# An attention and FFN block on one core: VectorE's normalisations of tile 3 ahead of its row maxima, rope's rotated half in SBUF, the FFN's first layer norm in the last batch

### What does this kernel compute?

```python
q_c = _rms_norm(x @ wq_down.T, q_norm_w)                       # 192 wide
q_nope = (q_c @ wq_up.T).reshape(bs, seq_len, NH, D_NOPE)
q_pe = (q_c @ wq_rope.T).reshape(bs, seq_len, NH, D_ROPE)
kv_c = _rms_norm(x @ wkv_down.T, kv_norm_w)                    # 64 wide
...
q_pe = _apply_rope(q_pe, cos, sin)
k_rope_shared = _apply_rope(k_rope_shared, cos, sin)
...
scores = jnp.einsum('bqhd,bkhd->bhqk', q, k) * scale
scores = jnp.where(causal[None, None], scores, -jnp.inf)
probs = jax.nn.softmax(scores, axis=-1)
out = jnp.einsum('bhqk,bkhd->bqhd', probs, v)
...
x = x + attention(_layernorm(x))
x = x + ffn(_layernorm(x))
x = x + recurrence(_layernorm(x))
x = x + ffn(_layernorm(x))
```

### What does the change do?

VectorE's two normalisations of a tile-3 unit (heads 2 and 3) move from behind the first row maximum to a place ahead of it. Rope writes the rotated half to a new SBUF tile `q_rot` and no longer back into the PSUM bank; the next unit's `q_up` then waits for rope's third operation, not its fourth. The layer norm ahead of the FFN of batch 0, with its transposes, moves from the third batch (five steps in each of units 4 to 7, transposes in 9 and 10) to the last one (two steps in each of units 4 to 13, transposes in 14 and 15). On ScalarE the squares for the RMS norms leave the copy of the down projection for the unit behind it, the scaling of the queries is cut in two (units 10 and 11), and these copies stand behind the normalisation of head 0, not ahead of it.

```diff
 TOKEN_AT = (0, 2, 3, 8, 10)
-NORM_AT = (1, 4, 5, 9, 11)
+NORM_AT = (1, 9)
...
-    u, m = (s, b + 1) if s < UNITS + 4 else (s - UNITS, BATCH if nb is None else nb + 1)
-    return (u, m) if m < BATCH else (-1, None)
+    u, m = (s, b + 1) if s < UNITS + 4 else (s - UNITS, BATCH + 1 if nb is None else nb + 1)
+    return (u, m) if m <= BATCH else (-1, None)
...
         q_tok = r2("q_tok", [P, 2, G, P], F32)
+        q_rot = r2("q_rot", [P, G, ROPE], F32)
         qt_hi = r2("qt_hi", [P, 2, G, P], F32R)
...
                 nc.scalar.copy(cd[:, t, :], down_bank(b, t)[:, 0:DOWN]).then_inc(dp_cp, 1)
+
+            def mean_squares(b, t):
                 act.wait_ge(dp_cp, b * TB + t + 1)
-
                 for k, (c0, c1) in enumerate(((0, QR), (QR, QR + KR))):
...
-            def query_scale(b):
+            def query_scale(b, k):
                 act.wait_ge(rms_ref, (RSQRT + 1) * (b + 1))
-                for t in range(TB):
+                for t in (2 * k, 2 * k + 1):
                     nc.scalar.activation(cd[:, t, 0:QR], cd[:, t, 0:QR], ACT.Copy, scale=rms_r[:, 2 * t:2 * t + 1])\
...
                 do(out_high, s - 5)
+                u, m = ahead(s, b, nb)
+                if 5 <= u <= 8 and m < BATCH:
+                    mean_squares(m, u - 5)
                 do(exp, s - 3, 2)
...
                 u, m = ahead(s, b, nb)
-                if 4 <= u <= 7:
-                    down_copy(m, u - 4)
-                if u in (9, 10):
-                    act_xt_part(m + 1, u - 9, bank[1])
-                if u == 11:
-                    query_scale(m)
-                if 12 <= u <= 14:
-                    feature_high(m, u - 12)
                 do(normalise, s - 3, 0)
+                if m == BATCH:
+                    if u in (14, 15):
+                        act_xt_part(m, u - 14, bank[1])
+                else:
+                    if 4 <= u <= 7:
+                        down_copy(m, u - 4)
+                    if u in (9, 10) and m + 1 < BATCH:
+                        act_xt_part(m + 1, u - 9, bank[1])
+                    if 12 <= u <= 14:
+                        feature_high(m, u - 12)
                 do(normalise, s - 3, 1)
                 do(pt_high, s - 4, 2)
+                if u in (10, 11) and m < BATCH:
+                    query_scale(m, u - 10)
...
             down_copy(0, 0)
+            mean_squares(0, 0)
             down_copy(0, 1)
+            mean_squares(0, 1)
             act.wait_ge(const_in, 16 * 7)
...
             down_copy(0, 2)
+            mean_squares(0, 2)
             down_copy(0, 3)
+            mean_squares(0, 3)
             act_tasks(act, N0 + 1, W0)
...
                 q, raw = q_tok[:, n % 2, :, KR:P], heads(bank[0])[:, :, KR:P]
-                turned = heads(bank[0])[:, :, 0:KR]
                 cs = cos2[:, i:i + 1, :].to_broadcast([P, G, ROPE])
...
                 free_after(dve, q_rope, k)
-                nc.vector.tensor_tensor(turned[:, :, 0:half], raw[:, :, half:ROPE], s0, ALU.mult).then_inc(q_rope, 1)
-                nc.vector.tensor_tensor(turned[:, :, half:ROPE], raw[:, :, 0:half], s1, ALU.mult).then_inc(q_rope, 1)
+                nc.vector.tensor_tensor(q_rot[:, :, 0:half], raw[:, :, half:ROPE], s0, ALU.mult).then_inc(q_rope, 1)
+                nc.vector.tensor_tensor(q_rot[:, :, half:ROPE], raw[:, :, 0:half], s1, ALU.mult).then_inc(q_rope, 1)
                 dve.wait_ge(q_rope, k + 3)
-                nc.vector.tensor_tensor(q, turned, q, ALU.add).then_inc(q_rope, 1)
+                nc.vector.tensor_tensor(q, q, q_rot[:, :, :], ALU.add).then_inc(q_rope, 1)
...
+                    if m == BATCH:
+                        if 4 <= u <= 13 and k in NORM_AT:
+                            if u == 4 and k == NORM_AT[0]:
+
+                                dve.wait_ge(x_add, 1 + TB)
+                            ln_step(len(NORM_AT) * (u - 4) + NORM_AT.index(k), BATCH, 0)
+                        return
                     if 4 <= u <= 7 and m + 1 < BATCH and k == 5:
                         at_norm(m + 1, u - 4)
-                    if 4 <= u <= 7 and m + 1 == BATCH and k in NORM_AT:
-                        if u == 4 and k == NORM_AT[0]:
-
-                            dve.wait_ge(x_add, 1 + TB)
-                        ln_step(len(NORM_AT) * (u - 4) + NORM_AT.index(k), BATCH, 0)
                     if 8 <= u <= 11 and k in TOKEN_AT:
...
                 do(recip, s - 3, 1)
+                do(normalise, s - 3, 2)
+                do(normalise, s - 3, 3)
                 between(3)
                 do(row_max, s - 2, 0)
-                if u in (9, 10):
-                    dve_xt_part(m + 1, u - 9, bank[1])
-                if 12 <= u <= 14:
-                    feature_low(m, u - 12)
+                if m == BATCH:
+                    if u in (14, 15):
+                        dve_xt_part(m, u - 14, bank[1])
+                else:
+                    if u in (9, 10) and m + 1 < BATCH:
+                        dve_xt_part(m + 1, u - 9, bank[1])
+                    if 12 <= u <= 14:
+                        feature_low(m, u - 12)
                 between(4)
-                do(normalise, s - 3, 2)
                 between(5)
-                do(normalise, s - 3, 3)
                 between(6)
...
                 do(out_low, s - 4)
-                if u == 19:
+                if u == 19 and m < BATCH:
                     split_values(m)
...
                 pe.wait_ge(qa_cp, 1 + b * UNITS + n)
-                free_after(pe, q_rope, 4 * (b * UNITS + n))
+                free_after(pe, q_rope, 4 * (b * UNITS + n) - 1)
                 if n == 0:
...
                 u, m = ahead(s, b, nb)
-                if 5 <= u <= 8:
-                    pe.wait_ge(dp_cp, m * TB + u - 4)
-                if u in (10, 11):
-                    pe.wait_ge(xt_lo_s, 2 * (m + 1) + u - 9)
-                if 13 <= u <= 15:
-                    pe.wait_ge(at_lo, 3 * m + u - 12)
+                if m == BATCH:
+                    if u in (15, 16):
+                        pe.wait_ge(xt_lo_s, 2 * m + u - 14)
+                else:
+                    if 5 <= u <= 8:
+                        pe.wait_ge(dp_cp, m * TB + u - 4)
+                    if u in (10, 11) and m + 1 < BATCH:
+                        pe.wait_ge(xt_lo_s, 2 * (m + 1) + u - 9)
+                    if 13 <= u <= 15:
+                        pe.wait_ge(at_lo, 3 * m + u - 12)
                 do(q_transpose, s - 2)
...
                 do(p_transpose, s - 4, 1)
-                if 4 <= u <= 7 or u in (9, 10) or 12 <= u <= 14:
-
-                    pe.wait_ge(qt_lo_s, 1 + b * UNITS + s - 1)
-                if 4 <= u <= 7:
-                    if u == 4:
-                        wait_xt(pe, m)
-                    down(m, u - 4)
-                if u in (9, 10):
-                    pe_xt_part(m + 1, u - 9, bank[1])
-                if 12 <= u <= 14:
-                    if u == 12:
-                        pe.wait_ge(tok_q, TB * m)
-                        pe.wait_ge(tok, token_count(m, 12))
-                    to_features(m, u - 12)
+                if m == BATCH:
+                    if u in (14, 15):
+                        pe.wait_ge(qt_lo_s, 1 + b * UNITS + s - 1)
+                        pe_xt_part(m, u - 14, bank[1])
+                else:
+                    if 4 <= u <= 7 or u in (9, 10) or 12 <= u <= 14:
+
+                        pe.wait_ge(qt_lo_s, 1 + b * UNITS + s - 1)
+                    if 4 <= u <= 7:
+                        if u == 4:
+                            wait_xt(pe, m)
+                        down(m, u - 4)
+                    if u in (9, 10) and m + 1 < BATCH:
+                        pe_xt_part(m + 1, u - 9, bank[1])
+                    if 12 <= u <= 14:
+                        if u == 12:
+                            pe.wait_ge(tok_q, TB * m)
+                            pe.wait_ge(tok, token_count(m, 12))
+                        to_features(m, u - 12)
                 do(project, s - 6)
```

### Where does the old version spend its time?

One profiled execution on the slowest core, in us unless ns is written; L12 is line 12 of the kernel. 1 busy time (PEld: TensorE's weight loads), 2 busy tenths in 40 slices (PEclk: granted clock), 3 DMA queues, 4 the chain that ended last, 5 costly groups with the idle time before them and its releaser, 6 DMA issues.

```text
span 840.5 us, 15154 instructions
## 1 busy us (share of the span) xinstructions
PE 754.4 (90%) x4556; PEld 645.4 (77%) x4556; DVE 671.4 (80%) x2204; ACT 613.0 (73%) x1512; POOL 459.1 (55%) x388
## 2 busy tenths in 40 slices
PE   4757888989888999888999899998998999999998
PEld 3646777877877877777887788886787797887987
DVE  3677898898889898899889888896775878778643
ACT  3455999987899987788998799996536674765232
POOL 0599999999999999999999998000000000000000
PEclk9797999999999999999999999999999999999999
DMA  9800000000000000000000100000000000000000
GB/s 241 269 0 2 1 1 2 1 1 1 2 1 2 2 1 1 2 2 1 2 1 2 38 2 1 2 1 2 1 1 1 1 1 1 1 1 26 26 26 26
DMA packets 15377, 14.54 MB, mean 17 GB/s; under 512 B 5792, under 2 KB 14432, under 8 KB 15040
## 3 DMA queue, kind: packets, MB, share of 16 engines
q1 hardware_dynamic: 13792, 11.41, 4.8%
q0 software_dynamic: 624, 2.12, 0.8%
q10 hardware_dynamic: 880, 0.04, 0.1%
HBM read 11.46 MB, written 2.10 MB: 16 GB/s over the span
## 4 chain that ended last, share of the span: by engine, by line
PE 60%; DVE 17%; issue 11%; ACT 11%; DMA 0%; DVEq 0%; ACTq 0%; SPq 0%
PE bank L628 11%; PE bank L630 11%; PE bank L629 11%; PE bank L1515 6%; ACT prob L838 4%; DVE pt_lo L1169 2%; PE bank L1542 2%; PE bank L1544 2%; PE bank L1529 2%; PE bank L1478 2%; PE bank L1532 2%; ACT prob L818 2%; DVE bias_m L1116 1%; ACT pt_hi L847 1%; PE bank L593 1%
## 5 line engine op out<-in xcount | busy, mean ns | idle before, releaser
L759 POOL TENSOR_SCALAR hot<-raw_gu,lut 128x352 f32<-128x352 int32 x120 | 177.2, 1477 | 12.2
L765 POOL TENSOR_TENSOR total<-total,hot 128x352 f32<-128x352 f32 (+1 forms) x168 | 158.2, 941 | 14.0
L1116 DVE CUSTOM_DVE_ANT_0 bank<-bank,mask 128x128 f32<-128x128 f32 (+3 forms) x256 | 126.1, 495 | 40.4 <-issue 39.5
L818 ACT ACTIVATE prob<-bank,bias_m 128x128 f32<-128x128 f32 (+3 forms) x256 | 136.3, 532 | 22.4 <-DVE bias_m L1116 22.2
L1515 PE MATMUL bank<-ident,prob 128*128 128x128 f32 x640 | 99.1, 278 | 23.3 <-ACT prob L838 15.3
L1169 DVE TENSOR_TENSOR pt_lo<-bank,pt_hi 128x512 fp32r<-128x512 f32 x160 | 109.0, 682 | 8.8 <-ACT pt_hi L847 8.3
L847 ACT CAST pt_hi<-bank 128x512 fp32r<-128x512 f32 x160 | 93.9, 588 | 25.2 <-PE bank L1515 16.8
L838 ACT ACTIVATE prob<-prob,rden 128x128 f32<-128x128 f32 (+3 forms) x224 | 105.9, 540 | 1.8 <-DVE rden L1152 1.2
L1515 PEld LDWEIGHTS bank<-ident,prob 128*128 128x128 f32 x640 | 73.2, 140 | 41.1 <-ACT prob L838 24.6
L759 POOL TENSOR_SCALAR hot<-raw_dn,lut 128x352 f32<-128x352 int32 (+1 forms) x60 | 86.8, 1446 | 6.1
L628 PE MATMUL bank<-kt_hi,qt_hi 128*128 128x128 f32 (+3 forms) x256 | 87.1, 340 | 3.1 <-ACT qt_hi L830 1.7
(11 more groups left out here) (208 smaller groups left out, 2084.7 us busy)
## 6 DMA issues: line engine op xcount, KB each, us to landing
x<-in_L_attn_a_x_dram SPq DMA_DIRECT2D x4, 512.0 KB, 7.3
wo_nat<-in_L_attn_a_wo_dram SPq DMA_DIRECT2D x1, 2048.0 KB, 13.6
out_dram<-x SPq DMA_DIRECT2D x16, 128.0 KB, 1.8
wqu<-in_L_attn_a_wq_up_dram SPq DMA_DIRECT2D x2, 768.0 KB, 8.7
wqr<-in_L_attn_a_wq_rope_dram SPq DMA_DIRECT2D x4, 192.0 KB, 7.6
raw_dn<-in_L_ffn_down_idx_dram POOLq DMA_DIRECT2D x1, 688.0 KB, 10.7
raw_gu<-in_L_ffn_gate_idx_dram POOLq DMA_DIRECT2D x1, 640.0 KB, 7.6
raw_gu<-in_L_ffn_up_idx_dram POOLq DMA_DIRECT2D x1, 640.0 KB, 8.1
```

Source lines behind the costliest of these rows:

```text
L759: nc.gpsimd.tensor_scalar((hot if v else total)[:, 0:n], raw[:, c:c + n], float(v), lut[:, v:v + 1], ALU.is_equal, ALU.mult).then_inc(lut_ ...
L765: nc.gpsimd.tensor_tensor(dst, total[:, 0:n], hot[:, 0:n], ALU.add).then_inc(lut_sum, 1)
L818: nc.scalar.activation(prob[:, n % 2, h, 0:w], bank[2 + h % 2][:, 0:w], ACT.Exp, bias=bias_m[:, n % 2, h:h + 1], scale=-1.0, accum_out=den ...
L1116: nc.vector.tensor_tensor_reduce(out=bank[2 + h % 2][:, 0:w], in0=bank[2 + h % 2][:, 0:w], in1=mask[:, TB * P - w:TB * P], scale=1.0, scal ...
```

### What were the times without the change?

| | before |
|---|---|
| time, median of 3 runs | 840.8 us (840.79 to 841.89) |
| the profiled execution | 842.3 us, span 840.5 us |
| mean granted TensorE clock | 0.986 |
| TensorE matmul busy | 754.4 us (90%) |
| VectorE busy | 671.4 us (80%) |
| ScalarE busy | 613.0 us (73%) |
| GpSimd busy | 459.1 us (55%) |

### What was expected?

The prediction took TensorE to set the pace through attention while still idling, with VectorE close behind. Terms of minus 5, 3, 1 and zero gave 840.8 - 9 = about 832 us, range 821 to 842.

### Faster or slower?

Run time went down by 1.1%.

The kernel went from 840.79 us (median of 4 runs, 838.84 to 841.89) to 831.22 us (median of 4 runs, 830.57 to 832.42); the ratio is 0.989 with a 95% interval of 0.9868 to 0.9913. All of it lies in the attention part: VectorE's last addition of an attention output to x starts at 575.8 us for 587.3 before.

The account below looks back on a forecast made before the run.

Parts of the forecast that it names:

- Rope: TensorE's next-unit projection stops waiting for VectorE's last addition, 11.0 us of waits in all; half counted, minus 5 us.
- Tile 3: Two VectorE normalisations per unit fill its 10.6 us idle ahead of the 512-wide row maxima; a third counted, minus 3 us.
- a way to a slower time: Delayed first row maximum holds up ScalarE's exponentials, about 12 us, eating all gains, near 844 us; chance of slower 0.12.
- ScalarE's order: On ScalarE, squares moved to the next unit and query scaling cut in two: put at zero.
- The layer norm: Same work leaves batch 2, where TensorE idles, for a batch with no next one to prepare: minus 1 us.

### Why the time came out as forecast, and three of the four terms did not

**The main cause.** TensorE's projection of the next unit's queries had to wait until rope, on VectorE, had read the projection's PSUM bank for the last time. Rope used that bank as scratch, so its fourth operation was the last reader; with the scratch in SBUF the third one is. That part of the change alone took the kernel from 842.3 to 829.1 us (ratio 0.986). With the scratch in SBUF but the wait left on the fourth operation it took 850.5 us (ratio 1.011), so it is the earlier release that gains, not the place of the data. The place has a price of its own: 842.1 to 850.5 us. Before, the weight load for the projection starts just behind the addition's end (L1136, timeline of the kernel before; start, us):

```profile
282.02 0.29 DVE L1134 TENSOR_TENSOR bank<-bank,sin 128x128 f32<-128x128 f32 x1
...
282.34 0.42 DVE L1136 TENSOR_TENSOR q_tok<-bank,q_tok 128x256 f32<-128x256 f32 x1
282.50 0.34 PE L630 MATMUL bank<-kt_hi,qt_lo 128*128 128x384 f32 x1
...
282.88 0.19 PEld L1478 LDWEIGHTS bank<-wa_hi,qa_hi 128*128 128x128 f32 x1 [0.37 <-issue]
282.91 0.47 PE L1478 MATMUL bank<-wa_hi,qa_hi 128*128 128x512 f32 x1
```

With the rope part alone, the same unit's weight load runs while the addition is under way, and nothing waits:

```profile
281.32 0.28 DVE L1134 TENSOR_TENSOR q_rot<-bank,sin 128x128 f32<-128x128 f32 x1
...
281.63 0.43 DVE L1136 TENSOR_TENSOR q_tok<-q_tok,q_rot 128x256 f32<-128x256 f32 x1
...
281.79 0.34 PE L631 MATMUL bank<-kt_hi,qt_lo 128*128 128x384 f32 x1
281.80 0.19 PEld L1478 LDWEIGHTS bank<-wa_hi,qa_hi 128*128 128x128 f32 x1
...
281.97 0.39 PE L1478 MATMUL bank<-wa_hi,qa_hi 128*128 128x512 f32 x1
```

**Rope, forecast at minus 5 us, measured at minus 13.** The mechanism was right and the size wrong, in two places. The forecast halved 11.0 us because TensorE would meet ScalarE's normalised probabilities sooner; with rope alone that wait stayed as it was (25.6 us for 24.6), so nothing came back there. And 11.0 us was the stall as the matmul rows show it, 28 times. The weight loads show it 45 times and 26.2 us: in the timeline above the weight load waits 0.37 us and the matmul shows no idle time at all. With rope alone the weight loads' wait fell by 18.3 us, to 7.9. The loss lies between the two: from the start of the matmul ahead of it to its own start the projection takes 0.41 us in the first timeline (282.50 to 282.91) and 0.18 in the second (281.79 to 281.97), a loss of 0.23 us; summed over the 64 units this distance was 31.6 us before and 16.1 with rope alone, 15.5 us less, near the 13 measured.

**Tile 3, forecast at minus 3 us.** The forecast let the two normalisations fill VectorE's idle time ahead of the first maximum, while ScalarE would be busy until the later maximum came. Alone the part did nothing (ratio 0.9992, 0.9972 to 1.0013). Both steps failed: the idle time ahead of the 512-wide maxima fell only from 10.6 to 8.9 us, and ScalarE was there first. Between the projections of units 1 and 2 of the second batch, with this part alone, ScalarE idles 1.37 us ahead of the exponential:

```profile
188.31 0.69 DVE L1116 CUSTOM_DVE_ANT_0 bank<-bank,mask 128x512 f32<-128x512 f32 x1
...
189.10 0.69 ACT L818 ACTIVATE prob<-bank,bias_m 128x512 f32<-128x512 f32 x1 [1.37 <-DVE bias_m L1116]
```

It cost nothing there: the step between these projections took 10.47 us, and 10.43 in the kernel before; TensorE idles 1.12 and 1.08 us in it. Within the whole change the part costs: with only tile 3's order put back the kernel took 825.6 us instead of 831.2. The same place in the whole change shows the same 1.37 us, and a step of 10.45 us:

```profile
185.12 1.50 DVE L1172 TENSOR_SCALAR prob<-prob,rden 128x512 f32<-128x512 f32 x2
...
186.55 0.69 DVE L1129 CUSTOM_DVE_ANT_0 bank<-bank,mask 128x512 f32<-128x512 f32 x1
...
187.33 0.69 ACT L820 ACTIVATE prob<-bank,bias_m 128x512 f32<-128x512 f32 x1 [1.37 <-DVE bias_m L1129]
...
190.07 1.06 DVE L1148 TENSOR_TENSOR q_tok<-q_tok,q_rot 128x256 f32<-128x256 f32 x1
```

With rope alone, at the same place and with the maximum first, the exponential does not wait, and the step takes 9.66 us:

```profile
186.45 0.69 DVE L1117 CUSTOM_DVE_ANT_0 bank<-bank,mask 128x512 f32<-128x512 f32 x1
...
187.06 1.57 DVE L1160 TENSOR_SCALAR prob<-prob,rden 128x512 f32<-128x512 f32 x2
...
187.41 0.71 ACT L819 ACTIVATE prob<-bank,bias_m 128x512 f32<-128x512 f32 x1
...
191.22 0.71 DVE L1136 TENSOR_TENSOR q_tok<-q_tok,q_rot 128x256 f32<-128x256 f32 x1
```

In the units behind the start of a batch, what costs is mostly VectorE's own time (one profiled execution of each kernel). From rope of unit 0 to rope of unit 2 of a batch it runs the same 54 instructions in both kernels and hardly idles. For the second batch, first in the whole change, then with tile 3's order put back (stretch and its length in us, then busy us and instructions of PE, weight loads, VectorE, ScalarE and GpSimd, then granted clock, DMA share, GB/s):

```profile
178.77:198.94 20.17, 18.13 (x106) 14.40 (x105) 19.62 (x54) 15.54 (x38) 18.69 (x17) 1.00 0.00 1
```

```profile
179.45:197.58 18.13, 17.28 (x106) 14.52 (x105) 17.87 (x54) 15.57 (x37) 16.91 (x14) 1.00 0.01 1
```

Over batches two to four these stretches take 59.9 us against 54.1, and VectorE is busy for 58.2 of them against 53.4: 4.8 of the 5.8 us. Of these, 3.0 us are rope's six additions, 1057 to 1082 ns each in the whole change and 424 to 716 with tile 3 put back, and 0.9 us the normalisations. So the order moved instructions between SBUF tiles to moments at which they took longer, in units in which VectorE hardly idles; over the whole span the additions are no longer than with tile 3 put back (583 and 597 ns in the mean). Why they fall so stays open.

The forecast had named a way to a slower time, exponentials held up by the first maximum, at a price of 12 us. The waits came (33.9 us for 21.2, the second with tile 3's order put back), but VectorE idles only 1.0 us more in these stretches, so little of the price there can be theirs.

**ScalarE's order, forecast at zero, measured at minus 5.** Alone it took the kernel from 842.3 to 837.5 us (ratio 0.9955, 0.9931 to 0.9980). The forecast left out that TensorE's transposes of a unit wait for all of its normalisations, and that on ScalarE these stood behind a copy and two squares for the next batch in units 4 to 7 and behind four scalings of the queries in unit 11. TensorE's weight loads waited 24.6 us for probabilities before and 15.6 with this part alone; of the 9.0 us less, 7.6 lie in units 4 to 7 and 2.0 in unit 11.

**The layer norm, forecast at minus 1 us.** Alone no difference can be told (ratio 1.0015, 0.9983 to 1.0046). The forecast took the last batch for free because it prepares no next one; it pays 4.2 us in its units 4 to 15. The third batch's units 5 to 11 gained 5.3 us, but 3.2 of them came as well with tile 3's order alone, where the layer norm stood as before (50.2 us for 53.4): the kernel before, whose idle TensorE the forecast read, had a fall of the granted clock to 0.50 in that stretch. What is left for the layer norm is about 2 us.

**The sum.** Forecast 840.8 - 9 = 832, measured 831.2: the terms missed in opposite directions, rope and ScalarE's order far better than forecast, tile 3 worse. That they cancelled to within 1 us is luck. Rope, ScalarE's order and the layer norm alone make 1.41 + 0.45 - 0.15 = 1.7% together, and the kernel with those three took 2.1% less (1.5 to 2.6%): they add up within the uncertainty. Only tile 3 does not add: it is neutral alone and costs about 5.7 us beside the others (from runs that spread over 10 us). No run took the three pieces of ScalarE's order apart.

### What carries over to other kernels?

When a matmul waits for another engine to be done with its PSUM bank, count which operation reads the bank last, and move the scratch out of the bank so that an earlier one is the last; then move the wait too, for without it the move only costs. Read such a stall at the weight loads as well as at the matmuls, and by the distance between matmul starts. And judge a reordering against the schedule with the other changes in it: an order that cost nothing alone cost 5.7 us beside an earlier projection, in units where VectorE hardly idles, and in good part because its instructions between SBUF tiles then took longer.

### What did the runs show of the hardware?

An addition on VectorE with one operand in the PSUM bank took 424 to 426 ns in all 64 of its instances, 60 of which overlap an instruction of GpSimd. With both operands in SBUF it took 424 to 1160 ns, 583 in the mean; the three that run after GpSimd's last instruction took 424 to 426 (lines of that instruction, duration min/median/max in ns; first the kernel before, then after):

```profile
L1136 DVE TENSOR_TENSOR q_tok<-bank,q_tok x64: 424/425/426, 41.3 to 554.5; 128x256 f32<-128x256 f32 x64
```

```profile
L1148 DVE TENSOR_TENSOR q_tok<-q_tok,q_rot x64: 424/425/1160, 43.5 to 542.7; 128x256 f32<-128x256 f32 x64
```

The Trainium skill (SBUF — State Buffer, Who interferes with whom) says that a VectorE instruction with two SBUF inputs contends with a GpSimd instruction that reads SBUF; these rows agree, with 64 x 158 ns = 10.1 us of VectorE's time (37.3 us for 27.2).

Idle times of TensorE of like length were followed by a fall of its granted clock in some executions and not in others. After the change TensorE idles 1.76 us ahead of 463.07 us in the last batch, while VectorE's two splits of the values take 1.03 and 0.75 us (0.29 and 0.43 in the kernel before); in the stretch that follows the granted clock is 0.50, the 1.2 GHz level, for 2 us (columns as in the stretches above):

```profile
463.00:465.00 2.00, 1.93 (x12) 1.74 (x13) 1.61 (x12) 1.92 (x7) 1.81 (x3) 0.82 0.32 97
465.00:467.00 2.00, 2.00 (x9) 1.81 (x8) 1.97 (x9) 2.00 (x6) 1.92 (x2) 0.50 0.86 287
```

The step to unit 5 takes 8.33 us there, and 6.35 in the kernel before, where the clock stays at 1.00; the difference is as much as the last batch gives back (2.0 us). With tile 3's order put back TensorE idles 1.43 us at the same place, the clock stays at 1.00 and the step takes 6.93 us. The fall in the third batch of the kernel before came behind idle times of 0.56 and 1.08 us; with the layer norm alone moved, the same two idle times stand at the same place and the clock stays at 1.00 (steps of 9.19 and 7.68 us).
